# Key projections of the second head pair moved from the first attention units into the opening projections

## The edit

The four projections `("K", 1, c)` leave the lists of units 0 to 2. Each now stands at the end of the first projections of chunk `c` of x. The opening stage has 19 projections instead of 15, in a rotation over six banks of PSUM; the points at which VectorE casts its half of the next chunk move with them, and so do the waits for the banks. The quantization plan is computed from the job lists, so it changes too.

```diff
@@ FIRST_JOBS
     FIRST_JOBS.append(("K", 0, _c))
-    FIRST_JOBS += [("V", 0, 4 * _c), ("V", 0, 4 * _c + 2)]
+    FIRST_JOBS += [("V", 0, 4 * _c), ("V", 0, 4 * _c + 2), ("K", 1, _c)]
@@ unit_jobs
-    jobs[0] = [("K", 1, 0), ("K", 1, 1)]
-    jobs[1] = [("K", 1, 2), ("Q", 0, 3)]
-    jobs[2] = [("K", 1, 3), ("Q", 1, 0)]
+    jobs[1] = [("Q", 0, 3)]
+    jobs[2] = [("Q", 1, 0)]
     jobs[3] = [("Q", 1, 1)]
@@ bank_before
+FIRST_IN = {FIRST_BANK[i % 6]: job for i, job in enumerate(FIRST_JOBS)}
...
-    return ALL_JOBS[12] if i == len(FIRST_JOBS) else ALL_JOBS[i - 1]
+    return FIRST_IN[PB] if i == len(FIRST_JOBS) else ALL_JOBS[i - 1]
@@ pe, diag_half
                     if u + b > 0:
                         w.wait_ge(s_sd, 4 * u + b)
                     else:
-                        w.wait_ge(s_kv, KV_NO[ALL_JOBS[13]])
+                        w.wait_ge(s_kv, max(KV_NO[k] for k in FIRST_JOBS if k[0] != "Q"))
+                        w.wait_ge(s_qv, Q_NO[(0, 2)])
@@ dve
             for i, job in enumerate(FIRST_JOBS):
-                if i in (3, 7, 11):
-                    cast_x((i + 1) // 4)
+                if i in (4, 9, 14):
+                    cast_x((i + 1) // 5)
                 (evac_q if job[0] == "Q" else evac_kv)(job)
```

## What the kernel has to compute

```python
q, k, v = (heads(x @ W.T + b) for W, b in ((Wq, bq), (Wk, bk), (Wv, bv)))
scores = einsum('bqhd,bkhd->bhqk', q, k) * 64 ** -0.5
scores = scores * exp(-alpha * abs(i - j))
x = layernorm(x + heads_to_rows(softmax(scores) @ v) @ Wo.T + bo)
# every linear of the feed-forward quantizes its input and its weight to FP4 in blocks of 16
h = silu(fp4_linear(x, w_gate)) * fp4_linear(x, w_up)
x = layernorm(x + fp4_linear(h, w_down))
```

## Baseline

| | us |
|---|---|
| median of 3 runs | 1279.29 (1277.59 to 1283.74) |
| profiled execution, its own time | 1279.31 |
| span of its slowest core, core 3 | 1277.8 |
| spans of all cores | 1269.7 to 1277.8 |
| TensorE matmul busy in the span | 1162.8 (91%) |
| VectorE busy | 1027.7 (80%) |
| ScalarE busy | 711.2 (56%) |
| first score matmul, end of the opening stage | 56.48 from the span's start |

### Profiler output for the unedited kernel

The page is one execution under the profiler, slowest core; times in us unless marked ns, Lnnn a source line. Parts: engine busy times, 40 slices in busy tenths (PEclk is TensorE's granted clock), DMA queues, the critical chain, the costliest instruction groups (busy, mean ns, idle before and its releaser), DMA issues.

```text
span 1277.8 us, 20221 instructions; the slowest of 8 cores (1269.7 to 1277.8 us)
## 1 busy us (share of the span) xinstructions
PE 1162.8 (91%) x6112; PEld 487.9 (38%) x6112; DVE 1027.7 (80%) x1336; ACT 711.2 (56%) x833; POOL 246.5 (19%) x449
## 2 busy tenths in 40 slices
PE   2899999999999999988987696999999999999994
PEld 1433333333333333322222232444444444444442
DVE  4699989999999999999862286588888888888873
ACT  2388888898989989888797222222222222222221
POOL 1022222323222322312222343000000000100001
PEclk9999999999999999999898898999999999999998
DMA  8556555574554745457567269943434333433221
GB/s 221 190 141 150 125 134 131 134 157 117 142 133 133 149 134 148 133 147 195 144 165 184 53 205 321 283 92 99 101 84 92 81 81 92 98 97 94 77 67 61
DMA packets 180845, 172.13 MB, mean 135 GB/s; under 512 B 142018, under 2 KB 142018, under 8 KB 179716
## 3 DMA queue, kind: packets, MB, share of 16 engines
q1 hardware_dynamic: 162804, 131.90, 39.3%
q0 software_dynamic: 15024, 33.18, 10.5%
q10 hardware_dynamic: 2912, 5.77, 1.7%
HBM read 111.30 MB, written 34.34 MB: 114 GB/s over the span
## 4 chain that ended last, share of the span: by engine, by line
PE 54%; DVE 18%; issue 11%; DMA 10%; ACT 4%; POOL 2%; SPq 1%; DVEq 1%; POOLq 0%; ACTq 0%
PE ps L670 12%; PE ps L682 12%; PE ps L703 11%; PE ps L610 7%; PE ps L547 5%; PE ps L513 5%; DVE Q L821 2%; DVE qr L477 2%; ACT PT L1013 2%; DVE SD L831 2%; DMA xst<-xT 2%; DVE wst L482 2%; DVE wqo L490 2%; DMA den_scr<-AV 2%; DVE wqo L484 2%
## 5 line engine op out<-in xcount | busy, mean ns | idle before, releaser
L1013 ACT ACTIVATE PT<-ps,tab 128x1024 bf16<-128x1024 f32 x384 | 413.2, 1121 | 61.4 <-PE ps L547 60.8
L610 PE MATMUL ps<-PT,V 128*128 128x512 bf16 (+1 forms) x1280 | 303.1, 344 | 2.8 <-ACT PT L1013 0.4
L547 PE MATMUL ps<-Q,KT 64*128 64x512 bf16 (+1 forms) x1280 | 206.1, 344 | 44.4 <-DVE SD L831 30.8
L670 PE MATMUL ps<-wgT,x1qT 128*128 128x512 bf16 (+1 forms) x768 | 169.4, 364 | 13.2 <-DMA x1qT<-x1q 13.2
L682 PE MATMUL ps<-wuT,x1qT 128*128 128x512 bf16 (+1 forms) x768 | 167.8, 361 | 1.7 <-DVE hb L925 1.7
L513 PE MATMUL ps<-xTs,wqk 128*128 128x512 bf16 x512 | 145.2, 392 | 26.1 <-ACT xTs L983 22.3
L703 PE MATMUL ps<-wdT,hqT 128*128 128x512 bf16 x704 | 154.6, 379 | 0.4 <-DMA hqT<-hq 0.4
L610 PEld LDWEIGHTS ps<-PT,V 128*128 128x128 bf16 x1280 | 92.3, 98 | 155.3 <-issue 132.1
L1068 ACT ACTIVATE sg<-ps 128x512 f32<-128x512 f32 (+1 forms) x96 | 53.6, 559 | 159.9 <-PE ps L670 138.5
L547 PEld LDWEIGHTS ps<-Q,KT 64*128 64x128 bf16 x1280 | 54.6, 93 | 216.8 <-issue 215.8
L1076 ACT ACTIVATE junk<-ring 128x1024 bf16<-128x1024 f32 x15 | 15.9, 1057 | 175.6 <-DVE ring L933 175.6
(11 more groups left out here) (100 smaller groups left out, 1322.9 us busy)
## 6 DMA issues: line engine op xcount, KB each, us to landing
ring<-x_scr SPq DMA_DIRECT2D x32, 512.0 KB, 4.4
wst<-wg SPq DMA_DIRECT2D x22, 512.0 KB, 3.9
wst<-wu SPq DMA_DIRECT2D x22, 512.0 KB, 3.6
wst<-wd SPq DMA_DIRECT2D x16, 704.0 KB, 4.7
xst<-xT SPq DMA_DIRECT2D x8, 1024.0 KB, 27.7
recD<-rec_scr POOLq DMA_DIRECT2D x64, 128.0 KB, 3.8
out<-ring POOLq DMA_DIRECT2D x15, 512.0 KB, 3.0
wg_scr<-wtr SPq DMA_DIRECT2D x22, 256.0 KB, 2.1
```

The costliest lines, as they stand in the source:

```text
L547: return e.matmul(out=out, lhsT=KT[UNITS[u][0] % 2][r0:r0 + 64, kt * 128:(kt + 1) * 128], rhs=QR[u % 3][n][r0:r0 + 64, q0:q1], start=True, ...
L610: mm = e.matmul(out=ps_av[h][:, q0:q0 + wd], lhsT=VV[g][:, k, hp % 4, 8 * h:8 * h + 128], rhs=pt[:, c0:c0 + wd], start=(j == 0), stop=(j > ...
L670: mm = e.matmul(out=ps_g[n % 2][:, 0:F], lhsT=x1qT[tt % 2][:, i, :], rhs=wgT[:, n0:n0 + nn, i, :], start=(i == 0), stop=(i == NCT - 1))
L1013: e.activation(out=pt, in_=src, func=AF.Exp, scale=(sclB if before else sclA)[:, m:m + 1]).then_inc(s_exp, 1)
```

## Measured

New time over old: 1.0038, so close to no change.

The changed kernel takes 1285.09 us (median of 20 runs) and the kernel before, run beside it, 1279.66 us. The ratio is 1.0038 with a 95% interval of 1.0027 to 1.0050, or 4.9 us of 1280. The few executions, of these and the later kernels, in which one die had a lower clock count in the medians but are left out of the ratios. The profiled execution took 1282.41 us; its slowest core, core 1, has a span of 1280.9 us.

What follows compares the result with a forecast made beforehand. The opening and units 0 to 2 both lie on the path to the end, with no one engine the limit in those units. Attention 3.7 us later minus 5 us returned gives -1.3 us: 1278 us, range 1272 to 1284 us.

Steps and rivals of the forecast that it cites:

- harmless side effect: Units after unit 0: VectorE's plan refills the freed slots with quantization, which then ends sooner; no time was put on it.
- The opening: Opening projections: three of four moved projections add 5.4 us, 1.7 us may return, so attention begins about 3.7 us later.
- one projection free in the wait for x: Opening, before chunk 1: the first moved projection, 1.81 us, falls into TensorE's 2.70 us of waiting and costs nothing.
- the 5.4 us of the three projections: Opening: the three moved projections outside the wait for x add 5.4 us, at 1.81 us per projection.
- The twelve matmuls after the wait: Opening, chunk 1: with TensorE kept busy through the wait, this group may fall from 4.44 to 2.7 us, returning 1.7 us.
- Units 0 to 2 return 5 us: First attention units: removing four projections and their evictions returns between 3.0 and 7.2 us, taken as 5 us.
- The bound of 7.2 us: Units 0 to 2: upper end of the return, the TensorE time of four projections taken out, 4 x 1.81 us.
- the 3.0 us of VectorE's evictions: Units 0 to 2: lower end of the return, four evictions of 0.75 us taken out of VectorE.
- The refilled plan: Units after unit 0: VectorE's plan fills freed slots with quantization, which then ends sooner; no time was put on it.
- The strongest way to the other side: Units 0 to 2 return nothing, held by ScalarE and refilled VectorE, or weights land late; about 1283 us.
- weights that land late behind x: Opening: the second pair's weights land late behind x and hold TensorE's queue; the rival's other half, about 1283 us.

## Review

### Why the prediction was wrong

The forecast was 1278 us, a gain of about 1 us; the kernel came out 4.9 us slower, ratio 1.0038 (1.0027 to 1.0050). The main cause, some three fifths of the loss, is one that the forecast had only as a harmless side effect: the static plan that spreads the weight quantization over VectorE's steps is computed from the job lists, so moving four projections recomputed it for all units. With the change as it is and only the plan put back to that of before, the ratio falls from 1.0038 to 1.0015 (1.0003 to 1.0026), which makes the plan worth 0.23% or 2.9 us (by the two intervals about 0.9 to 5 us). The spans of all eight cores say the same: averaged over the executions that enter the ratios they are 1274.5 us before (beside the experiments), 1279.5 us with the change and 1276.1 us with the plan alone put back. The reverse agrees in direction: the kernel before, with no projection moved and only the new plan, is slower with a ratio of 1.0048 (1.0027 to 1.0069), though most of that loss, 5.0 us, arises in units 0 to 2, where it has both the added quantization and the four evictions. Units 3 to 23, whose jobs are the same in all four, take 430.7 and 430.8 us with the new plan and 427.8 and 426.4 us with the old one. The rest, 1.9 us, is what remains with the old plan: a longer opening and first units that return too little. The longer opening alone, with the four projections computed once more in the units, cost 1.7 us (ratio 1.0013, 0.9999 to 1.0026), so by the total time the first units returned nothing that can be measured.

**The opening: attention begins 3.7 us later, one projection free in the wait for x.** Right. The profiled executions show 61.0 us against 58.0 us for the first exponential, but with the change chunk 1 of x was ready 0.6 us earlier. From the end of VectorE's cast of that chunk to the first exponential it is 21.8 us before and 25.4 us with the change (medians of the cores), 3.7 us more. On the cores whose next twelve matmuls took 2.75 us it is 20.0 us before (two cores) and 25.4 us with the change (seven), which is the 5.4 us of the three projections. The free projection is shown by itself: with that one alone moved the first exponential comes at 57.4 us and the kernel takes 0.9986 (0.9972 to 1.0000) of the time before.

**The twelve matmuls after the wait may get their clock back and return 1.7 us.** Right for the profiled pair, with some luck: 2.75 us instead of 4.44 us, in a stretch whose granted clock went from 0.83 to 1.00. They took 2.75 us on seven of the eight cores with the change, but on two already before; and with the chunk 0 projection alone moved into the wait, on two again. So filling the wait did not bring the clock back by itself, and what decides it is not shown. And the forecast did not ask what happens to the clock at the place that the projections leave. Core 1 in unit 0, before, then with the change, then with the change and the plan of before (length, busy time of TensorE, its weight loads, VectorE, ScalarE, GpSimd, granted clock, DMA share, GB/s):

```profile
58.20:76.90 18.70, 16.84 (x92) 5.42 (x89) 16.02 (x24) 16.65 (x18) 0.00 (x0) 1.00 0.53 128
```

```profile
61.00:79.90 18.90, 14.97 (x75) 4.62 (x73) 16.32 (x24) 16.31 (x18) 0.00 (x0) 0.91 0.49 132
```

```profile
60.00:78.50 18.50, 15.87 (x75) 4.82 (x73) 14.48 (x22) 16.26 (x18) 0.00 (x0) 0.82 0.44 115
```

Unit 0 has 16 matmuls fewer, and TensorE, with gaps between its groups, fell for a while to the lower of its two clock levels (1.2 against 2.4 GHz), on all eight cores of the changed kernel and on none before. Six products of probabilities with V took 2.64 us there on core 1, against 1.47 us in the kernel before. The Trainium skill, in "TensorE: Matmul & The Clock Gate", section "Part 1: The HAM clock gate", says that the array's clock is gated by how busy it has been; the trace agrees, with the granted clock of 0.91 and 0.82 in a unit that lost work, and 1.00 in the same unit with the work repeated in it (61.6 to 80.3 us on core 1 in a kernel with the longer opening, in which units 0 to 2 compute the four projections once more). What the lower clock cost is not shown: the unit with 0.82 took 18.5 us, no longer than the 18.7 us of the one with 1.00.

**Units 0 to 2 return 5 us, between VectorE's 3.0 and TensorE's 7.2 us.** This is the step that failed first. They return 1.3 us (60.7 to 59.4 us), and 2.4 us even with the plan of before (58.3 us). TensorE's busy time fell, but that did not shorten these units as much. Unit 0 goes from 18.7 to 18.5 us at best, with ScalarE busy for 16.3 us of it and the clock down. With the change VectorE's freed slots were filled again, by 4.0 us of planned quantization (52.4 instead of 48.4 us in the three units, by the plan's own costs), 2.7 us of it in unit 0. The bound of 7.2 us was worthless, and the 3.0 us of VectorE's evictions turned out to be a ceiling rather than the floor.

**The refilled plan ends the quantization sooner, and no more than that.** Wrong, and about as large an error as the step before: 2.9 us, for which the forecast had put nothing, against the 2.6 us by which the return of units 0 to 2 falls short of 5 us with the old plan. The last operation of the weight quantization (its 60 operations of one kind, first and last start in us, core 1) before:

```profile
L490 DVE SCALAR_TENSOR_TENSOR wqo<-wqo,qs x60: 1209/1226/1627, 65.4 to 648.6; 128x1024 bf16<-128x1024 bf16 x44, 128x1408 bf16<-128x1408 bf16 x16
```

and with the change:

```profile
L491 DVE SCALAR_TENSOR_TENSOR wqo<-wqo,qs x60: 1212/1225/1626, 65.4 to 648.7; 128x1024 bf16<-128x1024 bf16 x44, 128x1408 bf16<-128x1408 bf16 x16
```

The new plan ends three steps sooner (step 12 of unit 28, not step 15), but by the clock it ends where it did. The four more operations in units 0 to 2 (57 instead of 53) shift the sequence of seven operations against the steps of every later unit. In the shifted plan an operation of 1.2 to 1.6 us stands between the diagonal block and the eviction of the keys in six units, and there TensorE waits for its one projection bank: in all 2.8 to 3.0 us on each of the 16 cores traced with the new plan (the change and the plan alone), and 0.3 us at most on the 32 traced with the old one and VectorE's order as it was. (On core 1 the kernel before has such an operation there in units 9 and 17, and TensorE does not wait for the keys.) The sum looks like the 2.9 us that units 3 to 23 lost, but that is in part chance: the six units with the wait are 2.0 us longer, and the other units differ by -1.5 to +1.1 us each, 0.9 us in all. The kernel with the new plan alone has the same unit lengths as the change to within 0.05 us in units 3 to 23, so it is the plan that sets them; how it does so outside the six waits stays open. Removal did not settle it: evicting the keys ahead of the division took the waits away but made VectorE wait for TensorE, and cost 18.8 us more in those units.

**The strongest way to the other side: the units return nothing, held by ScalarE and the refilled VectorE, about 1283 us.** That was closer to what happened in units 0 to 2, and its time was about 2 us below the one measured; it did not contain the loss in the later units, so the nearness is in part luck. Its other half, weights that land late behind x, did not occur: the first moved projection ran at 31.00 us right behind the values' projection, without a wait.

What stays open: the kernel with the longer opening, in which the units compute the four projections once more and the plan is the old one, loses only 1.7 us (ratio 1.0013, 0.9999 to 1.0026), though its attention starts 4.7 us later in the trace. Its units 0 to 2 are as long as before and units 3 to 23 1.1 us shorter, so the rest is recovered after unit 23, in a stretch that varies by 6 us from core to core.

### What to carry to other kernels

If a schedule is computed from the lists of work, a change of the lists is two changes; price the second by itself, by computing the schedule from the old lists. In a tuned interleaving a handful of operations moved at the front shifts everything behind them, and part of the price stands where an engine that works in a fixed order comes late to a single buffer. Fill waits that the trace shows (here 2.70 us for x, one projection) and leave the rest where another engine is the limit anyway.

### What was not expected of the hardware

The length of the units repeats closely from core to core and from kernel to kernel, as long as plan and jobs are the same: units 3 to 23 take 430.6 to 431.0 us on the 16 cores with the new plan, and 426.2 to 429.0 us on the 32 with the old plan and VectorE's order as it was. The two sets don't overlap, so a loss of 3 us in 1280, which the total time shows only over many runs, is seen in one trace of all cores.

VectorE's order is a knife's edge here. Putting one eviction of 0.75 us ahead of two operations of 0.7 us, once per unit, cost 18.8 us in units 3 to 23 of the change and 24.1 us (451.9 - 427.8) in those of the kernel before.
